# Pauses between GpSimd's indirect transfers: one for every two instead of one for every four

**Profiler page.** One profiled execution on the slowest core, in us unless ns is written; L12 is line 12 of the kernel. 1 busy time (PEld: TensorE's weight loads), 2 busy tenths in 40 slices (PEclk: granted clock), 3 DMA queues, 4 the chain that ended last, 5 costly groups with the idle time before them and its releaser, 6 DMA issues. The chain is left out here.

```text
span 1459.7 us, 28290 instructions
## 1 busy us (share of the span) xinstructions
PE 1060.0 (73%) x6833; PEld 871.0 (60%) x6834; DVE 808.0 (55%) x2855; ACT 561.5 (38%) x1647; POOL 867.7 (59%) x800
## 2 busy tenths in 40 slices
PE   3699889267485998922589980987789775489982
PEld 2599889243285998922588880433243323489882
DVE  5443524466863332436555543479966995554642
ACT  1356557456143665720223441441244112133431
POOL 3768764720175886372788674348723881788675
PEclk9899999678677999965699995899989996599996
DMA  8757587200043676620468881000000000378884
GB/s 250 259 196 254 184 267 238 66 1 0 0 146 125 230 236 205 213 81 5 155 230 268 274 259 38 1 0 0 1 0 0 0 0 0 111 240 269 269 264 134
DMA packets 198072, 199.54 MB, mean 137 GB/s; under 512 B 21492, under 2 KB 139590, under 8 KB 197958
## 3 DMA queue, kind: packets, MB, share of 16 engines
q1 hardware_dynamic: 123138, 136.22, 27.4%
q0 software_dynamic: 16384, 33.59, 7.8%
q10 hardware_dynamic: 58436, 28.41, 6.8%
HBM read 52.27 MB, written 49.02 MB: 69 GB/s over the span
## 5 line engine op out<-in xcount | busy, mean ns | idle before, releaser
L635 ACT ACTIVATE gelu_hid<-gelu_hb,gelu_weights 128x128 f32<-128x128 f32 x736 | 210.5, 370 | 136.6 <-PE gelu_hb L551 115.8
L551 PE MATMUL gelu_hb<-gelu_xsT,gelu_weights 128*128 128x128 f32 x1472 | 206.3, 286 | 7.5 <-issue 7.1
L562 PE MATMUL gelu_ob<-w,gelu_hid 128*128 x1472 | 201.5, 282 | 9.6 <-DVE gelu_ys L865 9.6
L551 PE MATMUL swiglu_hb<-swiglu_xsT,swiglu_weights 128*128 128x128 f32 x1472 | 202.2, 283 | 0.4 <-issue 0.4
L551 PEld LDWEIGHTS gelu_hb<-gelu_xsT,gelu_weights 128*128 128x128 f32 x1472 | 190.7, 203 | 8.2 <-issue 7.3
L562 PEld LDWEIGHTS gelu_ob<-w,gelu_hid 128*128 128x128 f32 x1472 | 186.3, 199 | 10.0 <-issue 10.0
L551 PEld LDWEIGHTS swiglu_hb<-swiglu_xsT,swiglu_weights 128*128 128x128 f32 x1472 | 185.7, 198 | 1.1 <-issue 0.6
L865 DVE TENSOR_TENSOR gelu_ys<-gelu_ob,bias 128x128 f32<-128x128 f32 x184 | 51.6, 290 | 232.8 <-PE gelu_ob L562 211.3
L1047 POOL DMA_INDIRECT slots_x<-gelu_xn,gelu_index x128 | 126.2, 986 | 74.9 <-DVE gelu_index L825 38.1
L856 DVE TENSOR_TENSOR swiglu_hid<-swiglu_sil,swiglu_hb 128x256 f32<-128x256 f32 x184 | 76.9, 418 | 153.4 <-ACT swiglu_sil L639 95.8
L1047 POOL DMA_INDIRECT slots_x<-swiglu_xn,swiglu_index x128 | 126.1, 985 | 50.5 <-issue 32.1
(11 more groups left out here) (352 smaller groups left out, 1971.4 us busy)
## 6 DMA issues: line engine op xcount, KB each, us to landing
gelu_weights<-w SPq DMA_DIRECT2D x184, 258.0 KB
swiglu_weights<-s SPq DMA_DIRECT2D x184, 256.0 KB
gelu_xs<-slots_x SPq DMA_DIRECT2D x46, 256.0 KB
slots_y<-gelu_ys ACTq DMA_DIRECT2D x92, 128.0 KB
swiglu_xs<-slots_x SPq DMA_DIRECT2D x46, 256.0 KB
slots_y<-swiglu_ys ACTq DMA_DIRECT2D x92, 128.0 KB
slots_x<-zeros SPq DMA_DIRECT2D x2, 1984.0 KB, 13.0
raw_s<-in_L_ffn_w ACTq DMA_DIRECT2D x12, 256.0 KB
```

What stands on the lines that cost most here:

```text
L551: last = pe.matmul(hb[j][:, c * P:(c + 1) * P], weights[:, j, c * P:(c + 1) * P], xsT[j // SET][:, j % SET, :], start=True, stop=True)
L562: last = pe.matmul(o, hid[:, r, c * P:(c + 1) * P], w2[:, bass.ds(e, 1), c, :].rearrange("p a d -> p (a d)"), start=c == 0, stop=c == CH - 1)
L635: last = act.activation(hid[:, j % RING, c * P:(c + 1) * P], hb[j][:, c * P:(c + 1) * P], ACT.Gelu, bias=weights[:, j, FF + c:FF + c + 1])
```

**Timings so far.**

| | before |
|---|---|
| time, median of 3 (lowest to highest) | 1458.53 us (1452.78 to 1462.05) |
| the profiled execution: its time, its span | 1461.44 us, 1459.7 us |
| mean granted TensorE clock | 0.864 of full |
| busy PE, DVE, ACT, POOL | 1060.0, 808.0, 561.5, 867.7 us |
| send transfers (L1047) | 128 + 128, median 960 and 959 ns |
| fetch transfers (L1062) | 256, medians 945 to 956 ns |
| pauses (L1034) | 46 + 42, median 1042 ns |
| GpSimd waiting for stored outputs before a pause | 17.9 us (gelu, 3 times), 18.3 us (swiglu, 4 times) |

**Reference program.**

```python
x = L0_attn_x                                        # (4, 1024, 128), float32
x = x + 0.5 * _L0_ffn_ref(_layernorm(x), ...)        # mixture "gelu0": 8 experts of 128 -> 512 -> 128
x = x + _L0_attn_ref(_layernorm(x), ...)             # state-space layer
x = x + 0.5 * _L0_ffn_ref(_layernorm(x), ...)        # mixture "gelu1", same weights
x = x + 0.5 * _L1_ffn_ref(_layernorm(x), ...)        # mixture "swiglu0": silu(x w1) * (x w3), then w2, hidden 256
x = x + _L1_attn_ref(_layernorm(x), ...)             # receptance layer
x = x + 0.5 * _L1_ffn_ref(_layernorm(x), ...)        # mixture "swiglu1"

# one mixture, per token:
topk_w, topk_idx = top_k(logits, 2)                  # two experts of eight
y = expert(x)                                        # of each chosen expert
out = sum of the two y, weighted by the gates        # (gelu: a layernorm follows)
```

**Patch.** The pause in `send` and in `fetch` comes after every two indirect transfers where it came after every four. Nothing else is touched: the lag, the output banks and the unpaused first sends are as they were.

```diff
-RUN = 4
+PAIR = 2
...
 def send(p):
...
-                        if p and n and n % RUN == 0:
+                        if p and n and n % PAIR == 0:
                             rest()
...
 def fetch(p, q, beside_products=True):
...
-                        if beside_products and g % RUN == 0:
+                        if beside_products and g % PAIR == 0:
                             rest()
```

**Predicted.** The prediction took GpSimd's fixed order of sends and fetches, not the products alone, to bound the mixtures at several points. Terms of 29 + 25 + 36 = 90 us gave 1549 us, lowered for unseen slack to 1540 us, range 1508 to 1558 us.

**After the run.** Slower: a run takes 6.0% more time than it did.

| | before | after |
|---|---|---|
| time, median of 8 runs each on one chip | 1458.99 us | 1546.67 us |
| ratio, 95% interval | | 1.0604 (1.0586 to 1.0623) |
| the profiled execution: its time, its span | 1461.44, 1459.7 us | 1548.74, 1546.9 us |
| mean granted TensorE clock | 0.864 | 0.845 |

The change made the kernel 87.7 us slower. The lines of the page after that answer to the table of before: the pauses have gone from 46 + 42 to 98 + 90, each as long as before, and TensorE's largest new wait stands in the second products of gelu (the columns after the bar are busy us, mean ns of one, and idle us before with what ended most of it).

What follows compares the result with a forecast made beforehand.

Steps and rivals of the forecast that it cites:

- the deduction at its end: Whole kernel: some of the 90 us should disappear in unseen slack between the waits, taking 1549 us to 1540 us.
- The price of a pause: GpSimd, sends and fetches: a pause costs about 1.13 us of GpSimd's time, 113 us for all 100.
- The places: Waits on GpSimd: gelu1 TensorE 16.06 us behind send 1, VectorE 10.82 us behind fetch 1; swiglu1 VectorE 2.27 us behind send 2.
- the terms: Added time by mixture: gelu0 25 us, gelu1 29 us for 26 pauses, each of two swiglu mixtures 18 us.
- the term of 11 us for sends 1 and 2: Swiglu, sends 1 and 2: 10 more pauses add 11 us before the power that VectorE waits for.
- The 7 us for fetch 1: Swiglu, fetch 1: 6 more pauses add 7 us, for which VectorE then waits.
- the last two pauses: Swiglu, end of the mixture: the last two added pauses are hidden and add nothing.
- pauses ahead of GpSimd's wait before fetch 1: Swiglu, fetch 0 and send 3: 6 more pauses, 7 us, are taken up by the 6.29 us wait.
- The 4 us taken off for gelu0: Gelu0: same as gelu1's 29 us less some 4 us by which GpSimd waits for stored outputs, giving 25 us.
- The way to the other side: Loads of `xs` and weights: sparser transfers leave room, TensorE stalls less, about 1443 us; faster by over 1% had chance 0.05.

**Why the prediction came true.**

The prediction said that the change adds 100 pauses of 1.13 us on GpSimd, that GpSimd's fixed order of sends and fetches is what TensorE and VectorE already wait for at several places, and that about 90 of the 113 us would reach the end. It gave 1540 us, 1508 to 1558 us. Measured were 1546.67 us, +87.7 us. The mechanism was borne out, and of the sum only the deduction at its end went the wrong way:

- The main cause of the 87.7 us is the pauses' own time on GpSimd, at the places where others wait for it. With a second pause put directly behind each old one, so that the transfers still went in fours, the kernel took 1533.6 us against 1461.26: 88 pauses cost 72 us, almost as much each as the 100 of the change.
- The price of a pause, 1.13 us, taken from the period of a pause and four sends (6.18 us), was right: a pause and two sends take 3.65 us after, again 1.13 us for the pause.
- The places were right in gelu. In the second gelu mixture the load behind send 1 comes 6.7 us later, and the step that needs the power behind fetch 1 starts 24.0 us later, for 22 more pauses ahead of it; VectorE waits 25.5 instead of 10.8 us there. TensorE, whose output banks VectorE doesn't empty meanwhile, stands 19.5 instead of 4.3 us. By mixture the terms were 25, 29, 18 and 18 us; measured 23.1, 28.8, 17.4 and 19.9.
- For swiglu the term of 11 us for sends 1 and 2 was right: VectorE starts the step behind send 2 11.1 us later. But only part of its path was named. The prediction gave it to VectorE's wait for the power behind send 2. That grew by 3.1 us only (2.27 to 5.38), as VectorE itself came later to it: TensorE's wait for the load behind send 1 grew by 8.0 us (2.25 to 10.22), a wait the prediction left out. The 7 us for fetch 1, and that the last two pauses, in fetch 2, are hidden, were right too: with a pause every two transfers in the fetches alone the swiglu mixtures grew by 7.1 and 6.9 us.
- That pauses ahead of GpSimd's wait before fetch 1 are hidden was right. With a pause every two transfers in fetch 0 and send 3 alone the swiglu mixtures, with 12 more pauses, changed by +0.1 and -0.4 us, and the kernel took 1461.84 us against 1461.26. In the change itself the wait of 6.29 us in the second swiglu mixture took up 4.9 us of the 6.8 us of six pauses: the stored outputs came later too, and fetch 1 starts 13.4 us later where 11 were foreseen. That is the larger part of 19.9 against 18 us in the second swiglu mixture.
- The 4 us taken off for gelu0 were there: its wait of 4.45 us before fetch 1 is gone. What the prediction didn't see is that this wait stands where GpSimd's own additions of `post_b` to `x`, four operations of 9.3 us in all behind send 3, had held VectorE for 10 us. Which step of VectorE they meet differs from kernel to kernel, so a term for gelu0 is good to a few us only.
- The deduction from 1549 to 1540 us, "some of it should disappear in slack that I can't see", was the step that missed. There was no further slack: the mixtures lengthened by 89.2 us against 90 in the sum, and the rest of the program gave back 2 us.
- The way to the other side, that sparser transfers would let the loads through, is refuted. With sparser transfers TensorE waited longer for its loads of `xs` (43.3 + 32.1 us after, 29.1 + 19.8 before). Without any pauses the kernel took 1421.07 us against 1459.62, TensorE waited less for its loads, and a send had the same median (959 ns against 960). A pause every two transfers in the sends alone cost 50.5 us, in the fetches alone 32.0.

The lower clock is not the main cause. In gelu1 the granted clock fell from 0.87 to 0.83 (windows over the mixture; the columns are the window, its length, busy us and count of PE, PEld, DVE, ACT and POOL, the clock, DMA share and GB/s), but TensorE's work there grew by 1.3 us only, while the mixture grew by 28.8. Over all four mixtures TensorE's busy time grew by 10.1 us (725.4 to 735.5), 7.3 of them in the second swiglu mixture, where the clock fell from 0.89 to 0.85. Whether any of that reached the end is not shown; it is at most a small part of 89.2 us, and TensorE stood still behind GpSimd meanwhile. Gelu1 before and after:

```profile
400.00:656.00 256.00, 201.07 (x1660) 197.96 (x1660) 102.50 (x519) 134.98 (x454) 174.07 (x167) 0.87 0.53 176
```

```profile
423.00:708.00 285.00, 202.38 (x1660) 199.33 (x1660) 109.14 (x521) 134.69 (x454) 202.53 (x193) 0.83 0.48 158
```

The Trainium skill, page "DMA: Bandwidth & Descriptors", section "SWDGE vs HWDGE vs iDMA", says that a transfer issued from GpSimd has its descriptors computed by GpSimd's own cores. The trace agrees as far as it can show it: a send holds GpSimd for 0.96 us, with 0.30 us to the next, so transfers and pauses queue on one engine and their times add. What GpSimd does in the 0.96 us the trace doesn't show.

The Trainium skill, page "SBUF — State Buffer", section "SBUF: two separate sides", describes a port pair for which GpSimd and VectorE exclude each other during an instruction: on VectorE's side operations in a 2-port mode or with two inputs in SBUF, against a GpSimd operation that reads SBUF. For GpSimd's long additions the trace agrees: beside them a VectorE operation of 0.22 us took 10.05 us in gelu0 before, and one of 0.17 us took 6.75 us in gelu1 after. For the pauses and the sends it doesn't show: VectorE's busy time was 802.4 us without pauses and 802.2 us with 140 (one every two transfers in the fetches alone). The 808.0 us with 88 and 815.9 us with 188 come from gelu mixtures in which the additions held VectorE, one before and two after.

**What to carry to other kernels.**

Before adding anything to an engine that works in a fixed order, go down that order and mark where another engine already waits for it and where it waits itself: the first pass a delay on in full (here 11 us for ten pauses in swiglu, 29 us for 26 in gelu1), the second can take it up to their length (12 pauses in swiglu for nothing measurable). They do so only where what is waited for stays put: GpSimd's waits of 5.09 and 8.39 us before fetch 2 of gelu took up nothing, because the outputs they wait for came later by about as much. Add the terms; a general deduction for unseen slack made this forecast worse. A pause put in on purpose should be tested against none: here the 88 of the kernel before cost 38.5 us and bought nothing. And the price of an added one is not that of one taken out (0.88 against 0.44 us each), since other waits take over as the first are removed.

**What the runs showed of the hardware.**

- The first send after a pause takes 1.03 us where the others take 0.96; so the mean send went from 986 to 1000 ns in the change and to 972 without pauses. Over all sends and gathers that is about 6 us of the 110.7 us by which GpSimd is busy longer; the pauses are 105. It is contained in the 1.13 us for a pause.
- GpSimd's additions of `post_b`, 9.3 us in all, held VectorE operations with inputs in SBUF for up to 10 us (0.22 to 10.05 us in gelu0 before), while VectorE's `gelu_ys`, which reads an output bank, ran beside them in its usual time (0.57 us for two at 573.22 us in the kernel after).
- In the last 14 us of the 19.5 us for which TensorE stood in gelu1, its granted clock was 0.50 (1.2 GHz), then 0.63 over 6 us and 1.00 (2.4 GHz) after that. Eight products took 2.07 us at first and 1.06 later. Windows over the stall and behind it, in the columns of above:

```profile
614.00:628.00 14.00, 0.00 (x0) 0.00 (x0) 1.85 (x8) 0.00 (x0) 10.25 (x11) 0.50 0.12 33
628.00:634.00 6.00, 5.96 (x34) 5.97 (x35) 5.38 (x24) 4.59 (x17) 1.04 (x1) 0.63 0.50 160
634.00:640.00 6.00, 6.00 (x56) 6.00 (x55) 3.86 (x19) 4.31 (x16) 0.74 (x1) 1.00 0.56 186
```

This stall so cost about 2.3 us more than its length: three groups of eight took 2.07, 1.91 and 1.46 us in place of 1.06 each. It is not a new cost of the change. Before, the stall of 4.34 us at the same place was followed by groups of 2.07, 1.92, 1.91 and 1.35 us, 3.0 us more than four of 1.06.
